# Attention and NF4 feed-forward block in one kernel: output tiles issued in another order between the banks of scores

**Profiler page.** One profiled execution on the slowest core, in us unless ns is written; L12 is line 12 of the kernel. 1 busy time (PEld: TensorE's weight loads), 2 busy tenths in 40 slices (PEclk: granted clock), 3 DMA queues, 4 the chain that ended last, 5 costly groups with the idle time before them and its releaser, 6 DMA issues.

```text
span 1782.7 us, 26807 instructions
## 1 busy us (share of the span) xinstructions
PE 1689.3 (95%) x8452; PEld 1421.4 (80%) x8452; DVE 1065.1 (60%) x1959; ACT 545.3 (31%) x1624; POOL 979.2 (55%) x1442
## 2 busy tenths in 40 slices
PE   8798999899899979898999989899999999999999
PEld 7677878787787868687877878788888888888887
DVE  6767777677777676776667766744564233233233
ACT  3333433333343434333334433334431100100100
POOL 6667576666667673767566676623333343343341
PEclk8899999999999999999999999999999999999999
DMA  5212221322212221213222222211110010010002
GB/s 186 81 63 73 71 82 52 104 80 75 72 63 74 68 96 31 91 53 104 75 81 72 64 69 71 84 52 41 47 36 1 36 36 0 35 35 0 35 0 94
DMA packets 57999, 110.72 MB, mean 62 GB/s; under 512 B 7392, under 2 KB 41696, under 8 KB 53856
## 3 DMA queue, kind: packets, MB, share of 16 engines
q1 hardware_dynamic: 48736, 94.40, 15.7%
q10 hardware_dynamic: 9216, 15.73, 3.5%
HBM read 79.17 MB, written 15.20 MB: 53 GB/s over the span
## 4 chain that ended last, share of the span: by engine, by line
PE 62%; DVE 12%; POOL 10%; DMA 7%; issue 6%; SPq 2%; ACT 1%; POOLq 0%; DVEq 0%; ACTq 0%
PE ps_r L934 27%; PE ps_o L934 11%; PE ps_p L934 9%; PE ps_s L934 9%; DMA w_raw<-w_qkv_dram 5%; PE ps_s L1033 4%; POOL qkv_lo L321 3%; PE ps_p L1051 2%; POOL probs L370 2%; DMA nf_am<-absmax_dram 2%; POOL qkv_hi L317 2%; POOL nf_line L355 2%; DVE nf_line L672 2%; DVE nf_line L680 1%; DVE nf_line L671 1%
## 5 line engine op out<-in xcount | busy, mean ns | idle before, releaser
L934 PE MATMUL ps_r<-xnT_hi,qkv_hi 128*128 128x512 f32 x768 | 305.5, 398 | 2.7 <-DVE xnT_lo L644 1.4
L934 PE MATMUL ps_r<-xnT_lo,qkv_hi 128*128 128x512 f32 x768 | 301.5, 393 | 0.0
L934 PE MATMUL ps_r<-xnT_hi,qkv_lo 128*128 128x512 f32 x768 | 300.8, 392 | 0.0
L370 POOL TENSOR_TENSOR probs<-probs,rsum 128x512 f32<-128x512 f32 x128 | 135.2, 1058 | 254.9 <-DVE rsum L727 254.8
L523 ACT ACTIVATE probs<-masked_s,negmax 128x128 f32<-128x128 f32 x512 | 198.9, 391 | 201.0 <-DVE negmax L719 200.9
L934 PE MATMUL ps_r<-wo_hi,oT_hi 128*128 128x512 f32 x512 | 215.1, 420 | 0.2 <-DVE resid L792 0.2
L426 POOL TENSOR_SCALAR hT_hi<-h_full 128x512 fp32r<-128x512 f32 x56 | 95.2, 1699 | 215.2 <-DVE h_full L876 215.2
L1033 PE MATMUL ps_s<-kT,qT 128*128 128x128 f32 x1024 | 150.3, 304 | 59.8 <-DVE masked_s L711 55.0
L934 PE MATMUL ps_r<-wo_lo,oT_hi 128*128 128x512 f32 x512 | 204.6, 400 | 0.0
L934 PE MATMUL ps_r<-wo_hi,oT_lo 128*128 128x512 f32 x512 | 203.7, 398 | 0.0
L1033 PEld LDWEIGHTS ps_s<-kT,qT 128*128 128x128 f32 x1024 | 142.8, 213 | 72.7 <-DVE masked_s L711 63.7
(11 more groups left out here) (96 smaller groups left out, 3722.0 us busy)
## 6 DMA issues: line engine op xcount, KB each, us to landing
w_raw<-w_qkv_dram SPq DMA_DIRECT2D x15, 1536.0 KB, 8.9
w_raw<-w_o_dram SPq DMA_DIRECT2D x16, 1024.0 KB, 4.9
vshift<-vtile ACTq DMA_DIRECT2D x48, 256.0 KB, 3.8
nf_q<-codes_dram SPq DMA_DIRECT2D x84, 128.0 KB, 2.3
nf_am<-absmax_dram SPq DMA_DIRECT2D x168, 64.0 KB, 2.8
w_ffn_dram<-nf_line SPq DMA_DIRECT2D x84, 128.0 KB, 1.7
w_raw<-w_ffn_dram SPq DMA_DIRECT2D x7, 1536.0 KB, 6.2
out_dram<-resid SPq DMA_DIRECT2D x16, 256.0 KB, 2.0
```

The source lines that it names most:

```text
L370: pool.tensor_tensor(p, p, rsum[:, j, :, None].broadcast_to([P, 4, P]), ALU.mult).then_inc(sem("normalised"), 1)
L934: last = pe.matmul(ps, s, m, start=(a == 0), stop=(a == n - 1))
```

**Old kernel.**

| what | value |
| --- | --- |
| time, median of 3 runs (lowest to highest) | 1781.41 us (1778.08 to 1784.95) |
| profiled execution: span | 1782.7 us |
| profiled execution: TensorE busy | 1689.3 us (95%) |
| VectorE busy | 1065.1 us (60%) |
| GpSimd busy | 979.2 us (55%) |
| ScalarE busy | 545.3 us (31%) |
| TensorE idle until the mask was added (L711 to L1033) | 55.0 us, 22 times |
| TensorE idle until probabilities were normalised (L370 to L1051) | 17.0 us, 19 times |

**Task.**

```python
x = x + attention(layernorm(x))      # x: 2 x 1024 x 512, f32
x = x + ffn(layernorm(x))
# attention: 32 query heads in 8 groups that share keys and values, head size 128,
#            causal window of 64
s = einsum('bhgnd,bhmd->bhgnm', q, k) * scale
p = softmax(where(mask, s, -inf))
o = einsum('bhgnm,bhmd->bhgnd', p, v)
return o.reshape(B, N, N_Q * HD) @ wo.T
# ffn: gate, up and down weights are NF4 codes times a scale for each block of 64
h = silu(x @ Wg.T) * (x @ Wu.T);  return h @ Wd.T
```

**Modification.** On TensorE, output tiles 0 and 1 now both stand between the second and third bank of scores; tile 2 comes behind the fourth bank, and tile 3 behind the first two transposes of probabilities. On VectorE, the residual adds move with them.

```diff
@@ VectorE, step
                 softmax(1)
                 add_out(0)
                 recip(0)
+                add_out(1)
+                recip(1)
                 softmax(2)
-                recip(1)
                 softmax(3)
                 recip(2)
-                add_out(1)
+                add_out(2)
                 pT(0)
                 pT(1)
+                if ahead:
+                    add_out(3)
                 nf_parts(nf_probs)
-                add_out(2)
                 recip(3)
                 oT(0)
                 pT(2)
                 oT(1)
-                if ahead:
-                    add_out(3)
                 point("values1")
@@ TensorE, step
                 out_tile(0)
+                out_tile(1)
                 scores(2, 0)
                 scores(2, 1)
                 scores(3, 0)
                 scores(3, 1)
-                out_tile(1)
+                out_tile(2)
                 if first:
                     values_of(i, c + 1)
                     keys_of(i, c + 1)
                 probs_T(0)
                 probs_T(1)
-                out_tile(2)
+                if ahead:
+                    out_tile(3)
                 values(0)
                 probs_T(2)
                 values(1)
-                if ahead:
-                    out_tile(3)
                 point("values1")
                 probs_T(3)
```

**Forecast.** TensorE was taken to set the pace in attention; about 12 even steps at 1.6 us and 11 odd ones at 0.5 us lost give 25 us, so 1806 us, slower by 1.4%, range 1786 to 1820.

**After the run.** New time over old: 1.0302, so slower.

| | before | after |
| --- | --- | --- |
| time, median (lowest to highest) | 1780.87 us (1778.08 to 1784.95) | 1833.01 us (1829.70 to 1837.89) |
| ratio, 95% interval | | 1.0302 (1.0282 to 1.0321): slower |
| profiled execution: time, span | 1784.95 us, 1782.7 us | 1829.70 us, 1827.9 us |
| TensorE busy | 1689.3 us (95%) | 1695.4 us (93%) |
| VectorE busy | 1065.1 us | 1073.6 us |

A forecast was written before the change was run, and what follows sets the result against it.

The forecast's parts named there:

- The mask gap would be filled and the gain would not last: Odd attention steps: output tile 1 fills 2.75 us of TensorE's 4.59 us mask wait, returned waiting at the fourth transpose.
- The even step would lose 1.6 us: Even attention steps, fourth transpose: VectorE adds tile 3 before the NF4 combine, so normalisation is late; 1.6 us lost each.
- The odd step would lose 0.5 us: Odd attention steps: the NF4 combine slips from 494.69 to about 496.6, partly made up beside fewer GpSimd splits; 0.5 us lost.
- The four steps without NF4 and the feed-forward stage would give nothing: Outside the NF4 attention steps: the four steps without NF4 and the feed-forward stage add neither gain nor loss.
- The strongest way to be faster: Odd steps keep the gap as gain, 11 times about 1.5 us, near 1765 us; chance of over 0.5% faster 0.08.

**Why the prediction was right and where it failed.**

The prediction said: slower, 1806 us, between 1786 and 1820, by 1.6 us in each of 12 even steps and 0.5 us in each of 11 odd ones. (Attention runs in 32 steps, in pairs of an even and an odd one; "regular" below means the 11 pairs in which the NF4 work is spread alike.) Measured were 1833.01 us: the direction was right, the forecast loss of 25 us half of the 52 that came. Of the 45 us between the two profiled executions the even steps of the regular pairs made 16, about as forecast, their odd steps 17 in place of 5.5, and the other ten steps 12, of which the prediction had at most 1.6.

The main cause of the measured outcome is that output tile 3 was moved ahead on both engines. VectorE works its queue in order. With the add of tile 3 ahead of the NF4 combine and the fourth reciprocal, it stood idle for tile 3 (1.18 us in the even step looked at), and all behind it came late. With tile 3 alone moved in the kernel before, the time rose by 68.6 us, to 1845.96 us; with tile 3 alone put back in the changed kernel, it fell by 31 us, to 1801.96 us; with only its add moved behind the fourth reciprocal in the changed kernel it fell by 21 us, to 1811.78 us. The effects of the parts do not add up. With tile 3 put back 22 us of loss are left; there TensorE waits 51.2 us, after 2.7 us in the kernel before, for the split of the probabilities ahead of the products with the values. How those 22 us divide between tiles 1 and 2 stays open.

The Trainium skill, "PSUM — Partial Sum Buffer", section "Engine vs sequencer instructions", says that the queues of ScalarE, VectorE and GpSimd are strictly first in, first out. The traces agree: the combine, which needs nothing of tile 3, started 0.61 us after the start of the add behind which it stood.

Point by point:

- *The mask gap would be filled and the gain would not last.* Right. TensorE's wait for the mask fell from 55.0 to 35.2 us and its wait for normalised probabilities rose from 17.0 to 72.4 us. With tile 1 alone moved the two changed by -26.0 and +22.2 us and the kernel was slower by 13.9 us: the filling tile is worth nothing, because the time that TensorE saves at the mask it spends waiting for GpSimd's probabilities a little later.
- *The even step would lose 1.6 us, by a normalisation of the fourth bank that starts about 3.5 us later.* Right. The even steps of the regular pattern became 1.5 us longer each; the normalisation started 3.4 us later and the stall was 1.7 us.
- *The odd step would lose 0.5 us, by its own NF4 combine slipping.* This is the step that failed. The odd steps lost 1.5 us each, 16.7 us in 11. Their own part, from the first mask to the fourth normalisation, did not grow: 15.2 us before, 15.0 after. But the first mask came 1.4 us later after the step's start. GpSimd normalises the even step's fourth bank, and only behind it does the NF4 and weight work whose last lines VectorE needs ahead of that mask. From that normalisation to the mask there were 29.8 us before and 29.2 us after: nearly a fixed length, so a normalisation 3.4 us late is a mask about 3 us late, of which TensorE's own longer even step hides only half. Delaying the fourth reciprocal in even steps alone, in the kernel before, showed it by itself: 22.9 us slower, at 1802.98 us, with even steps only 0.2 us longer and TensorE's wait for the mask up from 55.0 to 70.8 us. The prediction judged each step by its own waits and took the gap at the mask as given, where it should have carried the delay along GpSimd's queue.

  An early mask alone does not bring the odd step back, though. With the add of tile 3 behind the reciprocal, the mask was only 0.4 us later than before, and the odd step still took 44.5 us: TensorE waited 2.4 us ahead of the fourth transpose, and the stretch of lower clock now lay behind that transpose (granted 0.57 in 4 us of the step looked at, 1.00 in the changed kernel): from the fourth normalisation to its end the step took 12.9 us, where it was 11.3 before.
- *The four steps without NF4 and the feed-forward stage would give nothing; the steps at the start of a sequence had no term.* Right for the feed-forward stage (489.5 us from the last normalisation to the end in both kernels), too low for the steps: the four without NF4 lost 2.9 us, and the first two of the second sequence, in which the NF4 work is spread otherwise, 7.4 us together. In those two TensorE's wait for normalised probabilities rose from 3.8 to 10.5 us.
- *The strongest way to be faster, that the odd gap is kept as gain.* It did not happen: TensorE's idle time in an odd step rose from 4.3 to 5.5 us.

One term was missing, the clock. In the changed kernel a stretch behind a wait of 2.12 us shows matmuls of one shape at 0.63 us and then at 0.40 us; windows of that trace give a granted clock of 0.50 in the first stretch (1.2 GHz) and 1.00 in the second (2.4 GHz). The columns of the second fence are length, then busy time and instructions of each engine, the clock, the DMA share and GB/s.

```profile
600.77 0.66 PE L1051 MATMUL ps_p<-ident,probs 128*128 128x128 f32 x4 [2.12 <-POOL probs L370]
...
604.59 0.63 PE L934 MATMUL ps_r<-xnT_hi,qkv_hi 128*128 128x512 f32 x1
...
605.38 0.40 PE L934 MATMUL ps_r<-xnT_hi,qkv_lo 128*128 128x512 f32 x1
```

```profile
602.00:605.00 3.00, 3.00 (x9) 2.35 (x8) 1.39 (x2) 0.66 (x2) 2.52 (x6) 0.50 0.37 98
607.00:610.00 3.00, 3.00 (x15) 2.48 (x14) 2.07 (x5) 1.11 (x3) 1.46 (x5) 1.00 0.26 77
```

TensorE was busy 6.1 us longer in the changed kernel with the same instructions, 1695.4 against 1689.3 us, at a mean granted clock of 0.972 against 0.974; that is about the size of this term in the profiled execution.

**What to carry to other kernels.**

A wait on one engine is worth filling only if what stands behind it does not go by another engine's pace: look for the chain that sets the end of the wait, and ask where TensorE stands next. When work on an engine that runs in order is moved ahead, count what stands behind its wait, and follow each late result through the queues of the engines that use it into the next round of the loop, not only to the first stall. A delay can be handed on although the engine in between is not busy all the time: GpSimd was busy for 54% of the changed kernel.

**What the runs showed of the hardware.**

Bringing the reciprocal ahead of tile 3's add, which cut TensorE's wait for normalised probabilities from 72.4 to 28.7 us, made the changed kernel slower, 1844.87 against 1833.01 us. TensorE's busy time grew by 11.5 us (1706.9 against 1695.4) at a mean granted clock of 0.966 against 0.972, and its idle time by 1.8 us, so most of the 12 us are lower clock, not waiting.

The four operations of an NF4 combine on VectorE took 0.42 us each with GpSimd idle beside them, in the even step, and up to 1.50 us beside GpSimd's splits, in the odd one. The Trainium skill, "SBUF — State Buffer", section "Who interferes with whom", says that a VectorE instruction with two inputs in SBUF contends with a GpSimd instruction that reads SBUF. The trace agrees: the operation of 1.50 us started 0.11 us behind a GpSimd subtraction of 1.32 us.
